# Slot attention stage: projections in two other PSUM banks, slot tiles and gate at the end of the step, next statistics between VectorE's passes

## What was changed

The four projections of a step get banks 7 and 4 instead of 0 to 3, and TensorE makes them in two pairs, ahead of each of the two slot logits products. The low-rank product follows the logits. All four slot tiles are made in the item's first step, two before the output projection and two after it, and the gate last, in bank 4; before, two slot tiles were made at the start of the next step. ScalarE copies the projections in one block, makes all four weights at the end of the step, and spreads the gate's functions among the copies of k and q in the next step. VectorE clips all four tiles around the gate product and the sum into x, moves the second scan to the step's end and the gate's product behind the second state copy, and makes the next item's statistics between the Newton pass and the logits.

```diff
@@ -1938,12 +1938,18 @@
         wait_ge(act, self.og_ready, b - 1)
         act.activation(sig[:, :], self.banks.of("gT")[:, :], ACT.Relu, bias=self.consts[:, 1:2]).then_inc(self.g_steps, 1)

-    def gate_sigmoid(self, act, b):
+    def gate_exponential(self, act, b):
         sig = self.sig[b % 2]
         act.wait_ge(self.g_steps, 3 * b + 1)
         act.activation(sig[:, :], sig[:, :], ACT.Exp, scale=-1.0, bias=self.consts[:, 1:2]).then_inc(self.g_steps, 1)
+
+    def gate_logarithm(self, act, b):
+        sig = self.sig[b % 2]
         act.wait_ge(self.g_steps, 3 * b + 2)
         act.activation(sig[:, :], sig[:, :], ACT.Ln, bias=self.sv.ones[:, 0:1]).then_inc(self.g_steps, 1)
+
+    def gate_sigmoid(self, act, b):
+        sig = self.sig[b % 2]
         act.wait_ge(self.g_steps, 3 * b + 3)
         act.activation(sig[:, :], sig[:, :], ACT.Exp, scale=-1.0).then_inc(self.sig_ready, 1)

@@ -2466,20 +2472,20 @@
         constants, memsets, x_loaded = nc.alloc_semaphore(f"{tag}_constants"), nc.alloc_semaphore(f"{tag}_memsets"), [
             nc.alloc_semaphore(f"{tag}_x_loaded{b}") for b in range(NB)]
         norm = Norm(nc, sv, f"{tag}_n", "xnT", keep=2, x_loaded=x_loaded)
-        slot = SlotAttention(nc, sv, tag, norm, last_slot=3)
+        slot = SlotAttention(nc, sv, tag, norm, last_slot=2)
         norm.xnT_used = slot.gT_done
         banks = Banks(nc, tag, 8, (
-            ("slot2", 2, 1, (slot.clip_done[2],)), ("slot3", 3, 1, (slot.clip_done[3],)), ("zk0", 5, 1, (slot.zk_ready[0],)),
-            ("state1", 7, 1, (slot.state_ready[1],)), ("kT", 5, 1, (slot.kT_ready,)), ("qT", 6, 1, (slot.qT_ready,)),
+            ("zk0", 5, 1, (slot.zk_ready[0],)), ("state1", 7, 1, (slot.state_ready[1],)), ("kT", 5, 1, (slot.kT_ready,)), ("qT", 6, 1, (slot.qT_ready,)),
             ("state2", 7, 1, (slot.state_ready[2],)),
             ("S0", 0, 1, (slot.m_ready[0],)), ("S1", 1, 1, (slot.m_ready[1],)), ("S2", 2, 1, (slot.m_ready[2],)), ("S3", 3, 1, (slot.m_ready[3],)),
             ("pT1", 6, 2, (slot.pz_ready[1],)), ("pT0", 5, 2, (slot.pz_ready[0],)), ("xnT", 4, 0, (norm.xnT_ready,)),
             ("state3", 7, 1, (slot.state_ready[3],)), ("zk1", 6, 1, (slot.zk_ready[1],)), ("wvT0", 5, 1, (slot.wvT_ready[0],)),
             ("A0", 0, 2, (slot.a_ready[0],)), ("A1", 1, 2, (slot.a_ready[1],)), ("A2", 2, 2, (slot.a_ready[2],)), ("A3", 3, 2, (slot.a_ready[3],)),
-            ("L1", 6, 1, (slot.lg_ready[1],)), ("L0", 5, 1, (slot.lg_ready[0],)), ("proj1", 1, 0, (slot.qkv_ready[1],)),
-            ("o", 4, 2, (slot.on_ready,)), ("proj0", 0, 0, (slot.qkv_ready[0],)), ("wvT1", 6, 1, (slot.wvT_ready[1],)),
-            ("ms", 5, 2, (slot.ln_ready,)), ("out", 6, 3, (slot.x_done,)), ("proj3", 3, 0, (slot.qkv_ready[3],)), ("proj2", 2, 0, (slot.qkv_ready[2],)),
-            ("low", 4, 0, (slot.lowT_ready,)), ("gT", 5, 0, (slot.gated_ready,)), ("slot1", 1, 0, (slot.clip_done[1],)), ("slot0", 0, 0, (slot.clip_done[0],))))
+            ("proj1", 7, 0, (slot.qkv_ready[1],)), ("proj0", 4, 0, (slot.qkv_ready[0],)), ("L1", 6, 1, (slot.lg_ready[1],)),
+            ("proj3", 7, 0, (slot.qkv_ready[3],)), ("proj2", 4, 0, (slot.qkv_ready[2],)), ("L0", 5, 1, (slot.lg_ready[0],)), ("low", 7, 0, (slot.lowT_ready,)),
+            ("o", 4, 2, (slot.on_ready,)), ("wvT1", 6, 1, (slot.wvT_ready[1],)), ("ms", 5, 2, (slot.ln_ready,)),
+            ("slot1", 1, 0, (slot.clip_done[1],)), ("slot0", 0, 0, (slot.clip_done[0],)), ("out", 6, 3, (slot.x_done,)),
+            ("slot3", 3, 0, (slot.clip_done[3],)), ("slot2", 2, 0, (slot.clip_done[2],)), ("gT", 4, 0, (slot.gated_ready,))))
         norm.banks = slot.banks = banks
         folding = FoldWeights(nc, sv, f"{tag}_w", slot)
         later = folding.loads(a)
@@ -2517,8 +2523,6 @@
                 pe.wait_ge(memsets, 3)
                 for s in STEPS:
                     for b in batch(s, 1):
-                        slot.slot(pe, b, 2)
-                        slot.slot(pe, b, 3)
                         slot.key_sums(pe, b, 0)
                         slot.states(pe, b, 1)
                         slot.turn_k(pe, b)
@@ -2543,33 +2547,38 @@
                         slot.attend(pe, b)
                     if s == LAST:
                         folding.multiply(pe)
+                    for b in batch(s, 0):
+                        slot.project(pe, b, 1)
+                        slot.project(pe, b, 0)
                     for b in batch(s, 1):
                         slot.slot_logits(pe, b, 1)
+                    for b in batch(s, 0):
+                        slot.project(pe, b, 3)
+                        slot.project(pe, b, 2)
+                    for b in batch(s, 1):
                         slot.slot_logits(pe, b, 0)
                     for b in batch(s, 0):
-                        slot.project(pe, b, 1)
+                        slot.low(pe, b)
                     for b in batch(s, 2):
                         slot.outputs(pe, b)
-                    for b in batch(s, 0):
-                        slot.project(pe, b, 0)
                     for b in batch(s, 1):
                         slot.turn_values(pe, b, 1)
                     if s == LAST:
                         pe.wait_ge(folding.products_kept, 1)
                     for b in batch(s, 2):
                         slot.mean_squares(pe, b)
+                    for b in batch(s, 0):
+                        slot.slot(pe, b, 1)
+                        slot.slot(pe, b, 0)
                     if s == LAST:
                         folding.turn_ternary(pe, 1)
                     else:
                         for b in batch(s, 3):
                             slot.project_out(pe, b)
                     for b in batch(s, 0):
-                        slot.project(pe, b, 3)
-                        slot.project(pe, b, 2)
-                        slot.low(pe, b)
+                        slot.slot(pe, b, 3)
+                        slot.slot(pe, b, 2)
                         slot.gate(pe, b)
-                        slot.slot(pe, b, 1)
-                        slot.slot(pe, b, 0)
                 folding.turn_ternary(pe, 0)

             @block.scalar
@@ -2579,77 +2588,68 @@
                 act.preload_act_table_set("natural_log_exp_and_others")
                 act.wait_ge(memsets, 3)
                 for s in STEPS:
-                    for b in batch(s, 1):
-                        slot.qkv_copy(act, b, 2)
-                        slot.low_copy(act, b)
-                        slot.gate_guard(act, b)
-                        slot.gate_sigmoid(act, b)
-                        slot.weights(act, b, 1)
-                        slot.weights(act, b, 0)
                     for b in batch(s, 2):
                         slot.exponential(act, b)
                     if s == LAST:
                         folding.copy(act)
                     for b in batch(s, 1):
-                        slot.weights(act, b, 2)
                         slot.key_log(act, b, 0)
+                        slot.k_copy(act, b)
+                        slot.gate_guard(act, b)
+                        slot.q_copy(act, b)
+                        slot.gate_exponential(act, b)
+                        slot.gate_logarithm(act, b)
+                        slot.gate_sigmoid(act, b)
                     for b in batch(s, 2):
                         slot.value_log(act, b)
-                    for b in batch(s, 1):
-                        slot.k_copy(act, b)
-                        slot.q_copy(act, b)
                     for b in batch(s, 0):
                         norm.normalise(act, b)
-                    for b in batch(s, 1):
-                        slot.weights(act, b, 3)
                     for b in batch(s, 2):
                         slot.value_inverse(act, b)
+                    for b in batch(s, 0):
+                        norm.copy(act, b)
                     for b in batch(s, 1):
                         slot.key_log(act, b, 1)
                         slot.values_copy(act, b, 0)
                         slot.key_inverse(act, b)
-                    for b in batch(s, 0):
-                        norm.copy(act, b)
                     if s == LAST:
                         folding.keep_products(act)
+                    for b in batch(s, 0):
+                        slot.qkv_copy(act, b, 1)
+                        slot.qkv_copy(act, b, 0)
+                        slot.qkv_copy(act, b, 3)
+                        slot.qkv_copy(act, b, 2)
+                        slot.low_copy(act, b)
                     for b in batch(s, 2):
                         slot.square(act, b)
-                    for b in batch(s, 0):
-                        slot.qkv_copy(act, b, 1)
                     for b in batch(s, 1):
                         slot.values_copy(act, b, 1)
                     for b in batch(s, 2):
                         slot.inverse_rms(act, b)
                     for b in batch(s, 0):
-                        slot.qkv_copy(act, b, 3)
```

(48 more changed lines are left out.)

## What the kernel has to compute

```python
H, M, CLAMP = 4, 64, 32.0
q, k, v = rope(x @ Wq), rope(x @ Wk), x @ Wv                      # by head
sk = clip(x @ sk_w1 @ sk_w2 + sk_b2, -CLAMP, CLAMP)               # slots of keys
sv = clip(x @ sv_w1 @ sv_w2 + sv_b2, -CLAMP, CLAMP)               # slots of values
wk = exp(sk); zk = cumsum(wk, axis=2)
S = where(tril, einsum('bhtd,bhsd->bhts', q, k), 0.0)
p = softmax(einsum('bhts,bhsm->bhtm', S, wk) * Dk ** -0.5 / zk)
wv = exp(sv); zv = cumsum(wv, axis=2)
A = where(tril, einsum('bhtm,bhsm->bhts', p / zv, wv), 0.0)
o = einsum('bhts,bhsd->bhtd', A, v)
g = x @ Wg
on = o * rsqrt(mean(o * o, axis=-1) + EPS) * gnorm_w
out = (on * g * sigmoid(g)) @ Wo
```

## Where the time went without the edit

| | us |
|---|---|
| time, median of three runs | 1714.1 (1712.29 to 1714.25) |
| the profiled execution, time | 1712.71 |
| the profiled execution, span | 1710.9 |
| busy in the span: PE / DVE / ACT / POOL | 1504.7 / 1190.1 / 1257.0 / 530.2 |
| two projections of 128 tokens, PE, at 139.42 | 1.46 |
| the low-rank product, PE, at 140.80 | 1.05 |
| four rope products, POOL, at 141.75, and the two passes after them | 5.00, 1.28, 2.20 |
| one clip, DVE, at 143.80 | 0.69 |
| two weights, ACT, at 145.71 | 1.13 |
| the gate's four functions, ACT, at 142.94, 143.66, 144.41, 145.17 | 0.69, 0.72, 0.72, 0.63 |

### One profiled run, no edit

The page is one execution under the profiler, slowest core; times in us unless marked ns, Lnnn a source line. Parts: engine busy times, 40 slices in busy tenths (PEclk is TensorE's granted clock), DMA queues, the critical chain, the costliest instruction groups (busy, mean ns, idle before and its releaser), DMA issues. The chain is left out here.

```text
span 1710.9 us, 37885 instructions
## 1 busy us (share of the span) xinstructions
PE 1504.7 (88%) x14142; PEld 724.0 (42%) x14142; DVE 1190.1 (70%) x1933; ACT 1257.0 (73%) x2113; POOL 530.2 (31%) x908
## 2 busy tenths in 40 slices
PE   7889987774699999998889999978874999999998
PEld 4666666662133333336633333345541333333356
DVE  4778777798999999967710000047878999999743
ACT  4654563697488888885689999926663888888863
POOL 3422342552323333334400010022221333333362
PEclk9999998797699999999999999989986999999999
DMA  4000000025434444420133333211333333333211
GB/s 132 1 1 2 1 2 1 1 82 166 142 102 111 107 110 111 107 62 27 45 89 98 94 100 97 66 36 39 99 108 113 84 91 89 89 92 92 67 38 38
DMA packets 140411, 125.42 MB, mean 73 GB/s; under 512 B 38411, under 2 KB 118341, under 8 KB 140229
## 3 DMA queue, kind: packets, MB, share of 16 engines
q1 hardware_dynamic: 130980, 121.90, 24.6%
q0 software_dynamic: 8192, 0.77, 0.9%
q10 hardware_dynamic: 1056, 0.33, 0.1%
HBM read 77.19 MB, written 44.96 MB: 71 GB/s over the span
## 5 line engine op out<-in xcount | busy, mean ns | idle before, releaser
L1700 ACT ACTIVATE m_probs<-m_psum 128x512 f32<-128x512 f32 (+1 forms) x768 | 511.6, 761 | 60.9 <-PE m_psum L1623 59.9
L1700 ACT ACTIVATE e_probs<-e_psum 128x512 f32<-128x512 f32 x512 | 276.4, 596 | 53.6 <-PE e_psum L1623 52.0
L1740 DVE TENSOR_REDUCE a_minus_max<-m_psum 128x2 f32<-128x1024 f32 x256 | 300.8, 1218 | 14.4 <-PE m_psum L1632 13.1
L1740 DVE TENSOR_REDUCE a_minus_max<-e_psum 128x2 f32<-128x1024 f32 x256 | 300.5, 1218 | 14.8 <-PE e_psum L1632 13.3
L1623 PE MATMUL m_psum<-m_q_stack,m_k_stack 114*32 114x512 bf16 (+1 forms) x4096 | 294.3, 384 | 6.6 <-DMA m_k_stack<-n_parts 4.4
L1643 PE MATMUL m_psum<-m_probs,m_v_ones 128*32 128x512 f32 x2048 | 269.5, 599 | 3.9 <-DVE m_pair L1690 2.6
L1623 PEld LDWEIGHTS m_psum<-m_q_stack,m_k_stack 114*32 114x32 bf16 (+1 forms) x4096 | 106.4, 96 | 224.2 <-issue 124.6
L1623 PE MATMUL e_psum<-e_q_stack,e_k_stack 126*32 126x512 bf16 x2048 | 157.5, 384 | 2.3 <-ACT e_probs L1700 2.2
L1643 PE MATMUL e_psum<-e_probs,e_v_ones 128*32 128x512 f32 x1024 | 132.2, 593 | 0.0
L1632 PE MATMUL m_psum<-m_k_stack,m_q_stack 48*128 48x512 bf16 x512 | 93.2, 400 | 31.8 <-DVE a_minus_max L1740 24.3
L1632 PE MATMUL e_psum<-e_k_stack,e_q_stack 60*128 60x512 bf16 x512 | 93.9, 400 | 29.4 <-DVE a_minus_max L1740 23.6
(11 more groups left out here) (402 smaller groups left out, 2630.3 us busy)
## 6 DMA issues: line engine op xcount, KB each, us to landing
polar_q<-m_late SPq DMA_DIRECT2D x24, 256.0 KB, 3.0
polar_k<-m_late SPq DMA_DIRECT2D x24, 256.0 KB, 3.2
m_q_stack<-polar_q SPq DMA_DIRECT2D x64, 96.0 KB, 2.3
m_k_stack<-polar_k SPq DMA_DIRECT2D x64, 96.0 KB, 2.4
ctx<-a_context_pairs SPq DMA_DIRECT2D x48, 128.0 KB
a_context_pairs<-slot_w SPq DMA_DIRECT2D x24, 256.0 KB, 2.2
m_q_stack<-dist_parts SPq DMA_DIRECT2D x192, 32.0 KB
m_k_stack<-dist_parts SPq DMA_DIRECT2D x192, 32.0 KB
```

What stands on the lines that cost most here:

```text
L1700: act.activation(self.buf.probs[(NT * m + c) % self.buf.PROBS][:, self.WIDE * part:self.WIDE * (part + 1), :], self.ps_s[i % self.PAIRS], ...
L1740: dve.tensor_reduce(self.minus_max[n % 2][:, k:k + NT + 1:NT], self.ps_r[r % self.TWOS], AX.X, ALU.max, negate=True).then_inc(self.two_fre ...
```

## Forecast, written ahead of the run

It took a loop through three engines to bound the first stage: a full step 2.0 us longer, taken as 1.5, over six steps 9 us, filling and draining unchanged, at 1723 us; 8 times in 10 between 1706 and 1734.

## Measured

Slower: a run takes 0.86% more time than it did.

The changed kernel takes 1731.55 us (median of 4 runs, 1728.35 to 1732.84), the kernel before 1714.17 us in the same comparison: 17.4 us more, ratio 1.0086 (95% interval 1.0066 to 1.0106). The profiled execution took 1728.35 us with a span of 1726.6 us, 15.7 us above that of before.

What follows compares the result with a forecast made beforehand.

Steps and rivals of the forecast that it cites:

- The first leg: From attention product to softmax exponential on ScalarE: 22.0 us instead of 20.3, through a later output projection and VectorE's passes.
- a loop through three: First stage: no engine fills the 33.54 us step; a loop through TensorE, ScalarE and VectorE bounds it.
- the output projection's end: On TensorE in the first leg: 16.6 us after the attention product instead of 13.1; VectorE's rms product waits for it.
- seven passes of VectorE: After the output projection: rms product, four clips, gate product and sum into x, 0.69 us each, reaching 21.4 us.
- The second leg: From exponential to VectorE's product with the inverse sums: gate functions replace two weights and idle time, plus 0.3 us.
- A full step: One turn of the first stage's loop: 2.0 us longer, taken as 1.5 because some passes may slip into waits.
- Filling and draining I take as unchanged: Start and end of the first stage's pipeline: no change in time expected.
- The other side: TensorE reaches key sums about 1.2 us earlier in each of seven steps; end about 1705 us; faster given 0.22.
- the rotation's wait of 1.86 us: On TensorE: with projections earlier, GpSimd's rotation no longer holds it back by 1.86 us.
- The sum of 9 us: Whole kernel: 1.5 us more per step over six full steps, giving 1723 us; slower given 0.65.
- the discount on the step: Full step's growth taken as 1.5 us instead of 2.0, since some VectorE passes may slip into waits.

## Looking back

### Why the prediction was right in its direction and short in size

The main cause of the loss is a loop of one step, attention product, rms product and clips, softmax exponential, inverse of the value sums, next attention product, which the change made longer at two places: 35.70 instead of 33.54 us. The first leg, from the attention product to the softmax exponential, grew by 1.55 us: the rms product waits for a later output projection, and the clips come behind it. The second, from there to VectorE's product with the inverse of the value sums, grew by 0.70 us: the gate's functions stand in it on ScalarE. With the output projection put ahead of the slot tiles and the exponential ahead of the last two weights, a step at full clock took 33.71 us, and the kernel 1721.8 us where the one before, beside it, took 1715.8. The larger lever in the loop is ScalarE's order. With the logarithm and the inverse of the value sums put ahead of the gate's functions and the normalisation (and with the gate product and the turn of x moved to fit), and all the rest of the change kept, the kernel took 1712.0 us, where the changed one took 1731.6 and the one before, beside it, 1715.0. The longer end of the step stayed in it, 21.85 us from the attention product to the exponential, and was outweighed.

- That no engine bounds the stage, but a loop through three, held. TensorE was busy 30.32 of 35.70 us after the change and still waited 2.02 us in one place.
- The first leg, from the attention product to the softmax exponential, was predicted to grow from 20.30 to 22.0 us and measured 21.85. Its terms: the output projection's end 16.6 us after the attention product, measured 16.89 (152.63 + 1.05 - 136.79); seven passes of VectorE 4.8 us, measured 4.3 (153.79 to 158.07); the two misses offset each other in part. The wait of the rms product for the output projection, 1.67 us, was in the trace. With the output projection issued ahead of all slot tiles, this leg became 20.59 us.
- The second leg, from the exponential to the product with the inverse sums, was predicted 0.3 us longer and measured 0.7 us. The step that failed: about 1.3 us of ScalarE's idle time was counted as filled by the gate. ScalarE's work in the leg grew by 1.47 us (from 7.71 to 9.18), but its idle time fell by only 0.77 (from 1.64 to 0.87). Of what remains, 0.81 us is one wait: ScalarE copies the key sums, TensorE turns k into the bank that this frees, and ScalarE waits for that. With the exponential moved ahead of the last two weights, the kernel took 1726.1 us; without two of the gate's functions, 1715.9.
- A full step was worked out as 2.0 us longer and then taken as 1.5, "since some of the passes may slip into waits". They did not: an undisturbed step grew by 2.15 us. From the first to the seventh attention product the loss was 10.7 us, where 9 was forecast.
- "Filling and draining I take as unchanged" is the term that was worst sized: 6.9 us were lost before the first attention product (66.68 instead of 59.81), 0 forecast. The first softmax exponential was already 5.36 us late (51.26 instead of 45.90). In the first full step the gate's functions stand ahead of the normalisation of the second item, which TensorE turns at 29.40 instead of 27.34 us; then TensorE ran at a granted clock of 0.64 (as a share of full speed) from 29.4 to 34.2 us, and the products from that turn to the first turn of the values took 5.27 instead of 3.13 us. The other 1.5 us were lost in the last leg, from the product with the inverse sums to the attention product: 5.37 us at a clock of 0.50, before 3.88 at 1.00. So about 3.6 of the 6.9 us lie in stretches at the lower clock. Without two of the gate's functions the clock was 1.00 throughout, and the first attention product came at 61.28 us. With ScalarE's order changed as above it came at 59.95 us, but the first exponential was still 3.0 us later than before (48.94); the leg behind it, at 6.62 instead of 10.03 us, made up for that.
- The other side, an end near 1705 us, rested on the key sums coming 1.2 us earlier. They did come 0.84 us earlier after the attention product (19.60 instead of 20.44 us), and the rotation's wait of 1.86 us went; but the next product needed ScalarE, which was behind, and the gain turned into the wait of 2.02 us.

The sum of 9 us stands against 17.4 measured: the loop and the growth of its first leg were right, the second leg grew by 0.4 us more than the sum had, the share of the filling was missing, and the discount on the step had no ground in the rows. That 1731.6 us still lies below the stated 1734 is owed to the width of the range, as no term stood for the filling.

What stays open: how much of the 17.4 us each of the two legs causes. In a serial loop, shortening either leg pays, so an experiment that recovers the time at one place does not show that the other place lost nothing. In the filling, no run separates the order of the functions from the clock: the clock fell in the changed kernel and held at 1.00 in both runs that shortened the filling by more than 5 us. The traces are of single executions, 1712.71 and 1728.35 us, which lie 1.5 and 3.2 us below the medians of their kernels; so the profiled spans differ by 15.7 us and the medians by 17.4.

### What to carry to other kernels

Where a stage is a loop through several engines, add up the legs of one turn before and after, and look on each leg for the engine that works without a pause: there every function moved in costs its whole length, though over the whole step it is idle almost half of the time (ScalarE 19.46 of 35.70 us busy). Price the filling too, since the first turns go through the same order with fewer items to hide it. A wait that is taken from one product is gained only if the next product on that engine doesn't need the one that is late.

### What the runs showed of the hardware

TensorE's clock gave and took more than some of the edits. With the output projection moved, the last leg of a step, after a wait of 1.21 us, ran at 0.50 (1.2 GHz) and took 5.37 us; in a step of the changed kernel, after the same wait, it ran at 1.00 (2.4 GHz) and took 3.80 us. In the changed kernel's step from 172.49 us on, the mean clock was 0.90 and the step still 35.69 us: the slower matmuls lay in the leg between exponential and product with the inverse sums, which at 0.67 took 10.04 us, as at 1.00 (10.05), since ScalarE sets its end. A dip costs what it covers of the loop. Why the clock fell in one case and held in the other, these runs do not show: ahead of the changed kernel's own first attention product, after the same wait of 1.21 us, that last leg also ran at 0.50 and took 5.37 us.

VectorE's passes with two inputs in SBUF took longer beside GpSimd's rotation. The subtraction from the logits took 1.22 us in the kernel before, with GpSimd idle, 1.44 us in the changed kernel beside GpSimd's products, and 2.18 us when the projections were put behind the logits and the rotation came later; the gate product took 0.68 us with GpSimd idle and 1.63 us beside the rotation's last pass. The Trainium skill ("SBUF — State Buffer", section "SBUF: two separate sides") says that GpSimd and a VectorE operation with two SBUF inputs lock a shared pair of ports for a whole instruction, and the trace agrees with it: the gate product started 0.20 us after the start of GpSimd's 1.27 us pass and ended 0.56 us after that pass's end, close to its own 0.68 us.
